# Linear attention and a ternary FFN on one core: where three weight comparisons keep their bytes, when two steps run, and the bank of the last FFN sum

## What was changed

The bytes of w1, w3 and w2 get three places of their own: the two input tiles `xt[0]` and `xt[1]`, which nothing reads any more by then, and the old place in `raw`. Both comparisons of w2 go from the end of slot 22 to the end of slot 18. w1's combining goes from the end of slot 21 into slot 22, behind that slot's feature step. The last FFN sum (b = 3) goes to PSUM bank 3, and its first matmul no longer waits for `residual2(2)`.

```diff
-        below = sb("below", [P, N1], mybir.dt.uint8)
-        below_tail = sb("below_tail", [P, DM], mybir.dt.uint8)
...
-        below_at = raw[:, res_at + 2 * DM:2 * PIECE].bitcast(mybir.dt.uint8)
-        below_of = [below_at[:, 0:N1], below[:, :]]
+        bytes_at = [a.bitcast(mybir.dt.uint8) for a in (xt[0][:, :, :].rearrange("p k t -> p (k t)"),
+                                                        raw[:, res_at + 2 * DM:2 * PIECE],
+                                                        xt[1][:, :, :].rearrange("p k t -> p (k t)"))]
+        below_of = [a[:, 0:n] for a, n in zip(bytes_at, (N1, N1, N2))]
...
-        y2_ps = ps[:, 2, :].rearrange("p (s d) -> p s d", s=2)
+        y2_ps = [ps[:, 3 if b == PAIRS - 1 else 2, :].rearrange("p (s d) -> p s d", s=2) for b in range(PAIRS)]
...
-                if j == 0 and b:
+                if j == 0 and b == PAIRS - 1:
+                    pe.wait_ge(v_xl, PAIRS)
+                elif j == 0 and b:
                     pe.wait_ge(f_r, b)
...
             def below_w2(i):
                 n, cols = PARTS2[i]
-                if i == 0:
-                    dve.wait_ge(v_t, 1)
-                at = below_of[0][:, 0:FULL] if i == 0 else below_tail[:, :]
-                nc.vector.tensor_scalar(at[0:n, :], raw2[0:n, cols], scale[0:n, 10:11], None,
+                nc.vector.tensor_scalar(below_of[2][0:n, cols], raw2[0:n, cols], scale[0:n, 10:11], None,
                                         ALU.is_lt).then_inc(v_bel, 1)
...
                 if j == 6:
                     if more:
                         feature(nxt + 1)
+                        if pair == 2:
+                            ternary(0, raw1)
                         times_cos(nxt + 2)
...
-                if n == 21:
-                    ternary(0, raw1)
-                if n == 22:
+                if n == 18:
                     below_w2(0)
                     below_w2(1)
                 if n == 23:
```

More of the change, by code:

```diff
@@ L545, in down @@
                     for m, gp in enumerate((g_hi, g_lo)):
-                        last = nc.tensor.matmul(y2_ps[:, s, :], gp[i % HC][0:n, s * P:(s + 1) * P], T2[0:n, j, :],
+                        last = nc.tensor.matmul(y2_ps[b][:, s, :], gp[i % HC][0:n, s * P:(s + 1) * P], T2[0:n, j, :],
                                                 start=(j == 0 and m == 0 and s == 0),
@@ L1051, in ternary2 @@
                 dve.wait_ge(v_bel, i + 3)
-                at = below_of[0][:, 0:FULL] if i == 0 else below_tail[:, :]
-                nc.vector.scalar_tensor_tensor(T2_at[0:n, cols], raw2[0:n, cols], scale[0:n, 5:6], at[0:n, :],
-                                               ALU.is_gt, ALU.subtract).then_inc(v_t, 1)
+                nc.vector.scalar_tensor_tensor(T2_at[0:n, cols], raw2[0:n, cols], scale[0:n, 5:6],
+                                               below_of[2][0:n, cols], ALU.is_gt, ALU.subtract).then_inc(v_t, 1)
             def silu_part(i):
@@ L1084, in residual2 @@
                 for s in range(2):
-                    last = nc.vector.scalar_tensor_tensor(r2[b % 2][:, s, :], y2_ps[:, s, :], scale[:, 2:3],
+                    last = nc.vector.scalar_tensor_tensor(r2[b % 2][:, s, :], y2_ps[b][:, s, :], scale[:, 2:3],
                                                           x_all[:, 2 * b + s, :], ALU.mult, ALU.add)
```

## The program it belongs to

```python
q, k, v = x @ Wq.T, x @ Wk.T, x @ Wv.T            # rotary tables on q and k
qf, kf = elu(q) + 1, elu(k) + 1
state += k_s[..., :, None] * v_s[..., None, :]; z += k_s
out = einsum('bhe,bhed->bhd', q_s, state) / (einsum('bhe,bhe->bh', q_s, z) + 1e-6)
x = layernorm(x + out @ Wo.T)
def ternary_quant(w):
    s = mean(abs(w))
    return clip(round(w / s), -1, 1) * s
g = silu(x @ ternary_quant(w1).T) * (x @ ternary_quant(w3).T)
x = layernorm(x + g @ ternary_quant(w2).T)
```

## Where the time went without the edit

| | before |
|---|---|
| median time | 296.89 us |
| profiled execution, own time | 295.49 us |
| its span | 293.7 us |
| TensorE matmul busy | 264.1 us (90%) |
| VectorE busy | 228.4 us (78%) |
| mean granted TensorE clock | 0.974 |
| TensorE busy, 160 to 180 us | 20.00 us of 20, clock 1.00 |
| TensorE busy, 180 to 200 us | 16.21 us of 20, clock 0.92 |
| VectorE busy, 180 to 200 us | 19.68 us of 20 |
| VectorE idle before its first instruction of slot 19 (163.69 us), and before its multiplication by cosines (168.33 us) | 0.82 us, 2.25 us |

### Its profile

How to read it: one execution, slowest core, us unless ns; L and a number is a source line. 1 busy time by engine, 2 the same in 40 slices (tenths; PEclk the granted TensorE clock), 3 DMA queues, 4 the chain that set the end, 5 groups by cost and what they waited for, 6 DMA issues and landing times.

```text
span 293.7 us, 5342 instructions
## 1 busy us (share of the span) xinstructions
PE 264.1 (90%) x2032; PEld 250.8 (85%) x2032; DVE 228.4 (78%) x403; ACT 151.3 (52%) x224; POOL 133.7 (46%) x93
## 2 busy tenths in 40 slices
PE   7978969991999999999999999869999999998971
PEld 7866849990999989989999999859989999997960
DVE  3798795997396796998868599996879867557873
ACT  4588935735254655554834453714464454432742
POOL 0389543436417335439445345460645345112552
PEclk9999999997799999999999999988999999999996
DMA  6947011000046010000000000000000000100002
GB/s 225 370 156 252 16 38 37 3 0 0 2 146 177 0 36 2 1 2 0 2 1 2 0 3 0 3 0 0 2 0 2 0 2 0 39 0 2 25 11 71
DMA packets 9016, 11.99 MB, mean 41 GB/s; under 512 B 502, under 2 KB 6432, under 8 KB 8992
## 3 DMA queue, kind: packets, MB, share of 16 engines
q1 hardware_dynamic: 8992, 11.67, 12.1%
HBM read 10.61 MB, written 1.05 MB: 40 GB/s over the span
## 4 chain that ended last, share of the span: by engine, by line
PE 55%; DVE 15%; ACT 5%; issue 4%; POOL 1%; POOLq 0%; DVEq 0%; ACTq 0%
PE ps L495 13%; PE ps L374 9%; PE ps L461 7%; PE ps L463 6%; PE ps L531 5%; PE ps L442 4%; PE ps L480 3%; PE ps L547 2%; ACT by_sin L652 2%; DVE by_cos L924 2%; PE ps L405 2%; DVE at_lo L976 2%; DVE by_cos L916 2%; PE ps L467 1%; DVE qf L935 1%
## 5 line engine op out<-in xcount | busy, mean ns | idle before, releaser
L1279 POOL TENSOR_TENSOR q_lo<-qf,q_hi 128x512 fp32r<-128x512 f32 x31 | 46.9, 1514 | 72.0 <-ACT q_hi L652 71.9
L1274 POOL TENSOR_TENSOR by_sin<-by_sin,cos_sin 128x1024 f32<-128x1024 f32 x19 | 47.3, 2488 | 27.8 <-ACT by_sin L652 27.6
L495 PE MATMUL ps<-wo_hi,at_lo 128*128 128x256 f32 x124 | 36.9, 297 | 14.7 <-DVE at_lo L976 8.0
L652 ACT ACTIVATE at_hi<-ps 128x512 fp32r<-128x512 f32 x31 | 18.6, 599 | 60.3 <-PE ps L480 60.3
L374 PE MATMUL ps<-xc_lo,w_hi 128*128 128x256 f32 x160 | 45.6, 285 | 3.6 <-POOL w_lo L1267 2.2
L652 ACT ACTIVATE by_sin<-ps 64x1024 f32<-64x1024 f32 x38 | 38.8, 1021 | 17.1 <-PE ps L374 16.6
L374 PE MATMUL ps<-xc_hi,w_hi 128*128 128x256 f32 x160 | 45.2, 282 | 0.0
L374 PE MATMUL ps<-xc_hi,w_lo 128*128 128x256 f32 x160 | 45.2, 282 | 0.0
L463 PE MATMUL ps<-state,qf 128*128 128x129 f32 x224 | 43.3, 275 | 0.0
L495 PEld LDWEIGHTS ps<-wo_hi,at_lo 128*128 128x128 f32 x124 | 24.5, 198 | 17.1 <-DVE at_lo L976 9.8
L916 DVE TENSOR_TENSOR by_cos<-ps,cos_sin 128x1024 f32<-128x1024 f32 x18 | 22.0, 1220 | 19.8 <-ACT by_sin L652 19.7
(11 more groups left out here) (130 smaller groups left out, 660.7 us busy)
## 6 DMA issues: line engine op xcount, KB each, us to landing
raw_ffn<-wo_t SPq DMA_DIRECT2D x4, 512.0 KB, 4.8
raw_ffn<-wq_t SPq DMA_DIRECT2D x3, 512.0 KB, 8.2
raw_ffn<-w_t SPq DMA_DIRECT2D x2, 682.0 KB, 4.9
xt<-x_t SPq DMA_DIRECT2D x4, 256.0 KB, 5.8
cos_sin<-tables SPq DMA_DIRECT2D x4, 256.0 KB, 4.7
x_all<-x_seq SPq DMA_DIRECT2D x1, 1024.0 KB, 6.4
out<-x_all SPq DMA_DIRECT2D x8, 128.0 KB, 1.7
raw_ffn<-w_t SPq DMA_DIRECT2D x1, 570.0 KB
```

What stands on the lines that cost most here:

```text
L495: last = nc.tensor.matmul(y_ps[:, c, :], ap[:, h * P:(h + 1) * P], wp[:, hh, :], start=(hh == 0 and m == 0 and c == 0), stop=(hh == HEADS ...
L652: return nc.scalar.activation(out_ap, in_ap, ACT.Copy)
L1274: nc.gpsimd.tensor_tensor(by_sin[u % 2][:, :, :], by_sin[u % 2][:, :, :], sin, ALU.mult).then_inc(g_sin, 1)
L1279: nc.gpsimd.tensor_tensor(q_lo[n % 2][:, :, :], qf[(GROUPS * pair + g) % 2][:, :, c * P:(c + 1) * P], q_hi[n % 2][:, :, :].bitcast(F32), A ...
```

## Timing with the edit

New time over old: 0.9763, so faster.

| | before | after |
|---|---|---|
| median time | 296.75 us (296.57 to 297.74, 4 runs) | 289.86 us (289.74 to 290.21, 4 runs) |
| profiled execution, own time | 295.49 us | 289.82 us |
| its span | 293.7 us | 288.0 us |
| TensorE busy, 180 to 200 us | 16.21 us, clock 0.92 | 19.91 us, clock 1.00 |
| VectorE busy, 180 to 200 us | 19.68 us | 19.90 us |

The change is worth 6.9 us: the ratio is 0.9763, with a 95% interval of 0.9739 to 0.9786.

The account below looks back on a forecast made before the run. TensorE was taken to set the pace up to slot 20 and from slot 24, VectorE's chain of waits in slots 21 and 22. 296.9 - 5.3 (slots) - 1.4 (end) + 0.2 = 290.4 us, range 288.8 to 293.6 us.

Parts of the forecast that it names:

- VectorE, not TensorE, sets the pace in slots 21 and 22: Slots 21 and 22: TensorE waits three times for VectorE's at_lo before an output projection, 4.3 us in all, longest 2.7 us.
- most of the comparisons' 4.3 us is blocked time: Slot 22: w2's comparisons take 1.85 and 2.47 us, the second mostly blocked by GpSimd's subtraction; quiet, the pair about 1 us.
- slot 18 takes the comparisons for 0 to 0.3 us: Slot 18: VectorE had waits of 0.8 and 2.3 us there, so the moved comparisons cost 0 to 0.3 us.
- the 0.2 us that the sum put in for this: The + 0.2 us in the forecast sum; the cost of the comparisons in slot 18 was put at 0 to 0.3 us.
- w1's combining takes 1.6 us in slot 22: Slot 21 ends 1.6 us earlier, slot 22 takes it back and loses 4.3 us; at_lo at about 193 instead of 196.5 us.
- milder form of failure: Slot 22 alone: the combining is blocked, at_lo comes at about 195.5 us, kernel 294 us; no chance of its own given.
- the slots give 5.3 us, 3.5 us of waiting and 1.8 us of half clock: Slots 21 and 22: 3.5 us less waiting for at_lo and 1.8 us of half clock not lost, kept to the end.
- the end gives 1.4 us: Last FFN sum: first matmuls wait 1.34 us for the residual emptying their bank; another bank lets them start, gain about 1.4 us.
- The strongest way to the other side: Slots 18 and 22: byte places and combining blocked 2 to 3 us each by GpSimd, half clock behind; about 298.5 us; slower 0.03.

## Review

### Why the prediction was right, and where its terms were off

Forecast were 290.4 us and a range of 288.8 to 293.6 us; measured were 289.86 us. The main cause of the 6.9 us is that w2's two comparisons no longer stand in VectorE's way in slot 22. With them put back there, the changed kernel took 295.86 us instead of 289.86 us, in a series in which the kernel before took 296.11 us. The kernel before, with only the comparison of 256 columns moved to slot 18, took 293.20 us instead of 296.11 us, and its trace was 4.0 us shorter from slot 8 to the end.

- **That VectorE, not TensorE, sets the pace in slots 21 and 22: right.** TensorE waited 3.8 us between 180 and 200 us for at_lo, the low part of the attention that VectorE makes for the output projection, and went on at half clock. After the change it is busy for 19.91 of these 20 us at full clock, and 163 of its matmuls fall into them instead of 119. VectorE is as busy as before there (19.90 us). What changed is that at_lo comes in time.
- **That most of the comparisons' 4.3 us is blocked time: right.** Forecast for slot 18 was about 1 us; the pair took 1.14 us there, and the 256 columns alone 0.35 us instead of 2.47 us. The Trainium skill states the reason on its page "SBUF — State Buffer", section "🔬 SBUF: two separate sides": GpSimd shares a pair of ports with those VectorE instructions that run in a 2-port mode or, against a GpSimd instruction that reads SBUF, have two inputs in SBUF, and whichever starts first holds it "for the whole instruction; the other fully blocks". The traces agree: in slot 22 the second comparison ends 0.16 us after GpSimd's subtraction of 2.95 us does. They agree also for at_lo, which has one of its two inputs in PSUM: it takes 0.68 us with GpSimd at work or not. No run changed GpSimd's side; that it is the holder is read from these ends and durations.
- **That slot 18 takes the comparisons for 0 to 0.3 us: right.** The mask of slot 19 comes 0.1 us later, and that of slot 20 doesn't, so the 0.2 us that the sum put in for this were not lost.
- **That w1's combining takes 1.6 us in slot 22: too low.** It took 2.65 us, as it met GpSimd's q_lo. That cost little, because the feature step ahead of it was no longer the one blocked (1.22 instead of 1.88 us). By the start of slot 21's mask the two executions differ by 1.29 us; with that taken off, at_lo of the long wait ended at 192.7 us, where about 193 us was forecast. The forecast had this blocking as its milder form of failure, with at_lo at about 195.5 us and a kernel of 294 us. So the condition came true and its price was wrong: the block cost 1.0 us, and the feature step gave back 0.7 us of it. That the combining met the short q_lo, and not GpSimd's multiplication by sines, which takes 2.9 us and starts 2 us later, the forecast did not foresee; in that it was lucky, and no run shows what a block by the longer one would have cost. With the combining put back in slot 21 the changed kernel took 290.90 us, and by its trace the move carries 0.84 us.
- **That the slots give 5.3 us, 3.5 us of waiting and 1.8 us of half clock: right in sum.** From slot 8 to slot 31 the trace is 5.40 us shorter. The chain's 12 matmuls behind the long wait went from 2.86 to 1.56 us and the turn from 0.82 to 0.44 us, 1.7 us of it. The other 3.7 us are near the 3.8 us of waiting, 1.12 and 2.66 us, which went altogether and not only to 3.5 us.
- **That the end gives 1.4 us: slightly too low.** It gave 1.57 us, and 1.59 us with the bank changed alone. The sum took the 1.34 us that the trace shows as idle, which counts from the modelled end of the matmul before. From start to start the gap was 282.09 - 280.47 = 1.62 us and is now 276.51 - 276.39 = 0.12 us: 1.50 us. To the start of the matmul behind these four it was 2.17 us and is 0.59 us, which is 1.58 us.
- **The strongest way to the other side, blocks of 2 to 3 us in slots 18 and 22 with half clock behind both: did not come.** GpSimd had only a short q_lo in slot 22 at that moment, and in slot 18 a power of 2 x 128 values that itself took 1.26 instead of 0.70 us.
- The three byte places by themselves changed nothing: with them alone the kernel took 296.66 us against 296.81 us.

The parts add up: from slot 8 to the end, 4.04 us for the last 256 columns, 1.58 us for the bank, and 6.97 - 4.04 - 1.58 = 1.35 us for the rest, which is near the 1.12 us wait of slot 21 and the 0.31 us wait that were still there with the 256 columns moved alone.

### What to carry to other kernels

An instruction's duration in a trace is not its work: 256 columns in 2.47 us beside 1280 columns in 1.85 us means that something holds it. Look for the engine whose instruction ends just before, and move the held one to a slot where that engine is idle; here that was worth 4.0 us for 0.35 us of work. Price a wait of TensorE with the matmuls behind it, and take gaps from start to start, not from a modelled end.

### What the runs showed of the hardware that had not been expected

- The same wait of TensorE can end with or without a fall of the clock. At 38 to 41 us all eight traces show a wait of 2.63 to 2.65 us. In two of them (the kernel before, and the byte places alone) the granted clock stayed at 1.00, that is 2.4 GHz; in six it fell to 0.50 to 0.61 between 42 and 44 us, at or near the 1.2 GHz level, and slot 4 then began 1.3 to 1.9 us later than in the first trace (0.1 us where the clock stayed). In slot 22 the wait of 2.66 to 2.7 us was followed by half clock in all four traces that have it, and waits of 1.12 us in none of six. No run here shows what decides between the two.
- GpSimd is held by VectorE as well: its power of 128x2 values took 1.26 us instead of 0.70 us when both comparisons ran beside it in slot 18, and ended 0.3 us after they did; beside the comparison of 256 columns alone it took 0.73 us.
